# Recurrence weights loaded during the last expert items, and opening matmuls of 128 columns

### Which function is being tuned?

```python
def step(h, z_t):                       # layer 0, leaky
    gate = jax.nn.sigmoid(h @ Wh.T + z_t @ Wz.T + b)
    h_new = jnp.tanh(h * leak + gate * z_t)
...
h = jnp.square(jax.nn.relu(jnp.einsum('ecd,edf->ecf', expert_in, w_key)))   # layer 1, experts
expert_out = jnp.einsum('ecf,efd->ecd', h, w_value)
y = out_pad[slot].reshape(B, T, D)
r = jax.nn.sigmoid(jnp.einsum('btd,ed->bte', xr, w_recept))
return r * y
...
def step(h, xs):                        # layer 2, GRU
    z = jax.nn.sigmoid(xzt + h @ U_z + vz)
    r = jax.nn.sigmoid(xrt + h @ U_r + vr)
    hh = jnp.tanh(xht + r * h @ U + vh)
    h_new = (1.0 - z) * h + z * hh
...
x = x + _L0_cond_ref(...)
x = x + _L1_cond_ref(...)
x = x + _L2_cond_ref(...)
x = x + _L3_cond_ref(...)
```

### What does the change do?

The loads of the recurrence weights leave the block of `combine` and go to the end of SyncE's stream in the items' block, each load behind the semaphore value at which the expert buffer that it overwrites has been read for the last time: `wz`, `wh` and `alpha` after the keys of the last item but one, two pieces of `ug` after the keys of the last item, the third piece of `ug` and the first of `wg` after the values of the last item but one, the other two of `wg` after those of the last. The order of the pieces changes from `wg`, `ug` to `ug`, `wg`. The opening matmuls write 128 columns of each bank where they wrote 512.

```diff
@@ -83,14 +83,6 @@
     sp.dma_start(k.alpha[:], dram["alpha"]).then_inc(k.leaky_in, 16)


-def load_gru(sp, k, dram):
-
-    for g in range(3):
-        sp.dma_start(k.wg[:, g], dram["wg"][g]).then_inc(k.gru_in, 16)
-    for g in range(3):
-        sp.dma_start(k.ug[:, g], dram["ug"][g]).then_inc(k.gru_in, 16)
-
-
 def wait_alone(k, engine, sem, value):

     engine.wait_ge(sem, value)
@@ -579,7 +571,7 @@
             pe.wait_ge(ready, 1)

             for n in range(8):
-                last = pe.matmul(k.banks[n][:, :], warm[:, 0:P], warm[:, :], start=True, stop=True)
+                last = pe.matmul(k.banks[n][:, 0:P], warm[:, 0:P], warm[:, 0:P], start=True, stop=True)
             last.then_inc(opened, 1)
             w_in = [k.wg[:, R], k.wg[:, Z], k.wg[:, H], k.wz] if with_g else [None, None, None, k.wz]

@@ -1003,6 +995,10 @@
                     sp.wait_ge(val_ps, before + 3)
                     load_val(before + 2, s)

+                def load_gate(to, name, g):
+
+                    sp.dma_start(to[:, g], dram[name][g]).then_inc(k.gru_in, 16)
+
                 load_x(0, 0)
                 load_x(1, 1)
                 sp.wait_ge(key_ps, FH)
@@ -1017,6 +1013,18 @@
                 next_key(less * 2 + 1, 1)
                 next_val(less * 2, 0)
                 next_val(less * 2 + 1, 1)
+
+                sp.wait_ge(key_ps, less * (2 * FH) + 3 * FH)
+                load_leaky(sp, k, dram)
+                sp.wait_ge(key_ps, less * (2 * FH) + 4 * FH)
+                load_gate(k.ug, "ug", 0)
+                load_gate(k.ug, "ug", 1)
+                sp.wait_ge(val_ps, less * 2 + 5)
+                load_gate(k.ug, "ug", 2)
+                load_gate(k.wg, "wg", 0)
+                sp.wait_ge(val_ps, less * 2 + 6)
+                load_gate(k.wg, "wg", 1)
+                load_gate(k.wg, "wg", 2)

             @block.tensor
             def _(pe):
@@ -1139,12 +1147,6 @@
         ry = sb("r_times_y", [P, TPC, KC, P])
         idx_ready, yt_ps, mulled, added = (sem("y_" + n) for n in ("idx_ready", "yt_ps", "mulled", "added"))
         block = ctx.enter_context(nc.Block())
-
-        @block.sync
-        def _(sp):
-
-            load_leaky(sp, k, dram)
-            load_gru(sp, k, dram)

         @block.vector
         def _(dve):
```

### What did one profiled run look like?

One profiled execution on the slowest core, in us unless ns is written; L12 is line 12 of the kernel. 1 busy time (PEld: TensorE's weight loads), 2 busy tenths in 40 slices (PEclk: granted clock), 3 DMA queues, 4 the chain that ended last, 5 costly groups with the idle time before them and its releaser, 6 DMA issues. The chain is left out here.

```text
span 10327.6 us, 674910 instructions
## 1 busy us (share of the span) xinstructions
PE 9742.9 (94%) x306958; PEld 8382.8 (81%) x306959; DVE 5856.6 (57%) x30433; ACT 3396.6 (33%) x18203; POOL 345.7 (3%) x999
## 2 busy tenths in 40 slices
PE   6888789999999889999999889999999889999999
PEld 4555589999999789999999779999999767777776
DVE  3444346666666446666666346666666345555554
ACT  2333223333333223333333223333333112222222
POOL 0000000000000000000000000000000000000000
PEclk9999999999999999999999999999999999999999
DMA  2101350000000440000000530000000620000000
GB/s 95 35 30 37 131 219 5 5 5 5 5 5 5 161 181 5 5 5 5 5 5 5 208 134 5 5 5 5 5 5 5 242 105 7 7 7 9 7 7 14
DMA packets 107616, 448.97 MB, mean 43 GB/s; under 512 B 14977, under 2 KB 64129, under 8 KB 79714
## 3 DMA queue, kind: packets, MB, share of 16 engines
q1 hardware_dynamic: 71138, 379.08, 9.4%
q10 hardware_dynamic: 28672, 12.60, 0.4%
q0 software_dynamic: 5120, 16.78, 0.4%
HBM read 360.11 MB, written 48.30 MB: 40 GB/s over the span
## 5 line engine op out<-in xcount | busy, mean ns | idle before, releaser
L180 PE MATMUL bank<-weights,h_gru 128*2 128x128 f32 x131072 | 4080.7, 273 | 56.3 <-DVE h_gru L832 34.7
L180 PEld LDWEIGHTS bank<-weights,h_gru 128*2 128x2 f32 x131072 | 3375.0, 106 | 596.1 <-DVE h_gru L832 405.8
L180 PE MATMUL bank<-weights,h_leaky 128*2 128x128 f32 (+1 forms) x65536 | 2319.6, 273 | 196.5 <-ACT h_leaky L709 181.6
L180 PE MATMUL bank<-weights,rh_run 128*2 128x128 f32 (+1 forms) x65536 | 2291.6, 273 | 5.3 <-issue 2.7
L180 PEld LDWEIGHTS bank<-weights,h_leaky 128*2 128x2 f32 (+1 forms) x65536 | 1850.2, 97 | 533.2 <-ACT h_leaky L709 468.1
L180 PEld LDWEIGHTS bank<-weights,rh_run 128*2 128x2 f32 (+1 forms) x65536 | 1784.1, 97 | 153.8 <-DVE rh_run L811 71.2
L808 DVE STREAM_TRANSPOSE r_t_run<-bank 128x32 f32<-128x32 f32 (+1 forms) x4096 | 781.4, 229 | 838.3 <-PE bank L180 819.8
L693 ACT ACTIVATE cand_and_keep_run<-h_t_run 128x2 f32<-128x2 f32 (+1 forms) x4096 | 773.0, 208 | 1320.7 <-DVE h_t_run L829 1320.7
L682 ACT ACTIVATE gate_r_run<-r_t_run 128x2 f32<-128x2 f32 (+1 forms) x4096 | 762.9, 206 | 1060.7 <-DVE r_t_run L808 1041.5
L829 DVE STREAM_TRANSPOSE h_t_run<-bank 128x32 f32<-128x32 f32 (+1 forms) x4096 | 781.6, 229 | 477.2 <-PE bank L180 421.2
L685 ACT ACTIVATE zero_and_z_run<-z_t_run 128x2 f32<-128x2 f32 (+1 forms) x4096 | 628.1, 200 | 1270.8 <-DVE z_t_run L813 1270.8
(11 more groups left out here) (159 smaller groups left out, 4538.6 us busy)
## 6 DMA issues: line engine op xcount, KB each, us to landing
weights<-in_w_key SPq DMA_DIRECT2D x64, 2048.0 KB, 11.5
weights<-in_w_value SPq DMA_DIRECT2D x64, 2048.0 KB, 13.1
ada_w_run<-in_w SPq DMA_DIRECT2D x16, 1024.0 KB
xin_run<-expert_in SPq DMA_DIRECT2D x256, 48.0 KB, 10.1
expert_out<-yo_run ACTq DMA_DIRECT2D x256, 48.0 KB, 7.0
weights<-in_wg SPq DMA_DIRECT2D x12, 1024.0 KB, 16.2
weights<-in_ug SPq DMA_DIRECT2D x12, 1024.0 KB, 22.0
expert_in<-zeros_run SPq DMA_DIRECT2D x16, 576.0 KB
```

What stands on the lines that cost most here:

```text
L180: last = pe.matmul(bank[32 * j:32 * j + m, 0:P], states[:, q - chunks.start, :], w[:, q, j * P:(j + 1) * P], start=False, stop=(q == KC - ...
```

### How fast was the old version?

| | us |
|---|---|
| median of 3 runs | 10350.49 |
| lowest, highest | 10348.07, 10367.06 |
| profiled execution | 10329.33 |
| its span | 10327.6 |
| PE busy in the span | 9742.9 (94%) |
| DVE busy in the span | 5856.6 (57%) |

### What did the forecast say?

With the combine still bounded by 13.41 us of VectorE work, each boundary was to gain 5.5 + 2 + 1.1 - 4 = 4.6 us, 18 for four, plus about 4 elsewhere: 22 us, so 10328 us, range 10308 to 10352.

### Faster or slower?

Run time stayed within half a per cent, up by 0.16%.

The changed kernel takes 10378.2 us (median of 14 runs, 10364.18 to 10385.67), the kernel before 10363.4 us (median of 14, 10348.07 to 10388.45). The ratio is 1.0016, 95% interval 1.0008 to 1.0023: the change costs about 0.16%, some 17 us, where 22 us were forecast to be gained. The forecast of 10328 us was counted from 10350.49 us, the median of the three runs known then; of the 50 us that it is off, 13 are that base.

A forecast was written before the change was run, and what follows sets the result against it.

The forecast's parts named there:

- what is given back: At each boundary, late stores of the last outputs (2.5 us) and TensorE's late code (1.5 us) were to cost 4 us.
- The gathers: In the combine, gathered rows were to land near 1.8 us, bringing the first transposes about 5.5 us earlier.
- Code in the last items: At the end of the expert items, TensorE's code loads were to meet the weights and cost 1.5 us per boundary.
- The last stores: At the end of the expert items, stores of the last outputs were to meet the weights and cost 2.5 us.
- VectorE's 4.59 us gap before the leak factors: VectorE's issue gap there was to shrink by 2 us, its code then being loaded without the weight traffic.
- The opening: Opening matmuls before the projections were to shrink by some 2.4 us and give back about 1.3 to slow clock, net 1.1.
- the last output stage and the first opening: Outside the four boundaries, these two places together were to gain about 4 us more.
- The strongest way to the other side: Late code and stores lose 11 us per boundary, clock eats the opening gain: 3.5 us worse each, 14 in all, 10364 us.
- within 0.2%: Outcome in which the whole kernel's time stays within 0.2% of the time before; given a chance of 0.39.

### Why was the prediction wrong?

The cause of the loss: the recurrence weights now travel while TensorE's code for the last items is being loaded and while the last output rows are being stored, and both come late on the path to the combine. At the second boundary that costs 6.5 and 4.6 us, more than the 4.8 us that the gathers gain, the 0.9 us of the opening and 0.2 us ahead of it. With the moved loads cut to a few columns the stretch from the last keys to the combine fell from 37.1 to 25.8 us, and the kernel became 0.36% faster than with them whole. The term that failed is the one for what is given back: 4 us were set at each boundary, and it is 11.1 at the second and 10.1 to 11.3 at the four.

Point by point:

- The gathers were to land near 1.8 us once the weights were out of their way, and their work was to start about 5.5 us earlier. The mechanism is right and the size a little large: they land in 3.7 us instead of 8.9, and the combine is 4.8 us shorter, bounded by VectorE's 13.46 us of work as forecast. The 1.8 us was read amiss: that row mixes two kinds of transfer, and the indirect stores alone have a minimum of 2.7 us.
- Code in the last items was to cost 1.5 us more, and cost 6.5. This term is the largest miss. One stop of 2.41 us stood in the trace before, in the last keys, while the DMA engines were busy, and was taken as the whole price. It was one instance of a price paid at every piece of code. After the change TensorE stops after each 128 value matmuls, for 2.46, 2.24 and 0.57 us, and behind the second stop the granted clock stands at 0.50, so that 128 matmuls take 5.37 us instead of 3.70: 1.7 us more, which the prediction had no term for. The 6.5 us count a shorter stop in the keys. With only the last two pieces of the gate weights loaded whole, which are issued when the last values are done, the stretch from the last keys to the last value matmul fell from 25.7 to 18.7 us, and the kernel became 0.28% faster than the changed one. That the stops are code loading rests on the trace: they have no semaphore behind them, one instruction packet belongs to each and TensorE goes on 1.3 to 1.6 us behind its end, the matmuls between the first two keep their pace, and with the bytes taken out the values run through. The Trainium skill, page "Runtime: NRT & Kernel Launch", section "Instruction fetch mechanics", says that an engine's code is refilled in blocks of 16 KiB or 256 instructions over DMA; 128 matmuls and their 128 weight loads are 256 instructions, and the trace has four packets with 0.07 MB, so it agrees. The section also says that crossing a block costs a step that is "mostly hidden"; before the change that holds in the values (383 matmuls in 11.16 us), under the weight traffic it does not.
- The last stores were to lose 2.5 us. The mechanism is right and the size too small: they lose 4.9, since they land in 6.5 us instead of 1.6 with 2 MB of weights issued at the same moment, and the copies that begin the combine come 4.6 us later behind the last value matmul. With only those 2 MB cut the stores land in 1.6 us and the kernel is 0.15% faster than the changed one, by intervals that just overlap.
- VectorE's 4.59 us gap before the leak factors was to shrink by 2 us without the traffic. That term was wrong too: the DMA share in the gap fell from 0.49 to 0.03, and the gap is still 4.16 us. The traffic explains at most 0.4 us of it; what the rest waits for stays open.
- The opening was to save 2.4 us and give back 1.3 to the low clock, net 1.1. Right: it takes 1.01 us instead of 3.57, and the first 96 projections take 4.58 us at a granted clock of 0.67 (mean of the 5.5 us from their start), where they took 2.88 us at 0.99; net 0.9 us at the second boundary.
- About 4 us more were to come at the last output stage and the first opening. The first opening gave 2.1 (5.36 us from its start to the first recurrence matmuls before, 3.21 after), the last output stage nothing (70.9 us from the last scan to the end in both). A gain that was not forecast came at the first boundary: TensorE waited there 6.73 us for the weights before the change. The opening now comes 1.9 us after the last add instead of 4.9, and most of what sets this boundary's loss of 0.9 us apart from the others is that.

The strongest way to the other side was named ahead, with 11 us lost at each boundary, 3.5 net, and 14 in all; 10.1 to 11.3, 3.7 on average, and about 15 to 17 us were measured. Its cause was named rightly, late code and late stores, though the clock did not eat the opening's gain. It had no chance of its own: its time lies in "within 0.2%", which had 0.39 and is what came, and outside the stated range of 10308 to 10352 us. It was weighed too lightly because the price of code was taken from a single stop, without asking how often code is loaded in that stretch.

### What carries over to other kernels?

A quiet stretch on the DMA engines is not free room if the engine on the critical path runs new code there: count the instructions behind a loop, expect a load of code every 128 matmuls with their weight loads, and see whether the engine hides it at the present traffic. Before a transfer is moved ahead, list the small transfers on the path in its new place (here code and last stores) as one lists those that it leaves; here TensorE stopped for 2.2 to 2.5 us at two loads of code, and the last stores landed 4.9 us later. Transfers that wait for the last stores, or lie under a loop whose code is already resident, would be the places to look at; that is untested here.

### What did the runs show of the hardware?

- TensorE's loop of four sets of 192 matmuls shows no instruction packet in 90 us, while the queue of the loads fills 96% of the DMA engines' time; the same matmuls behind the loop need a packet for each 128.
- Behind eight matmuls of 128 columns at the opening the granted clock is 0.50 for the first 3.5 us of the projections and 1.00 from then on, and the first 96 take 4.58 us. Behind eight of 512 columns it reached 1.00 within the first 0.5 us of the projections in the kernel before, and was 1.00 over all of them where they were put back; the 96 took 2.88 and 2.83 us.
- Dense matmuls met a lower clock after short stops: behind stops of 1.85, 2.46 and 2.24 us, with 3.7 us of matmuls between each two, the granted clock stood at 0.50 for 3.3 us in the middle of the values. Before the change, with one stop of 2.41 us in the keys, it stood at 1.00 there; with the last two pieces of the weights cut to a few columns it fell behind a stop of 2.73 us, one load of code earlier.
- Beside the 8 MB of weights the gathers landed in 8.9 us against 3.7 without them. Beside the last 2 MB of them the stores landed in 6.5 us against 1.6.
